# Reordering the routing stage of an attention and mixture-of-experts kernel

### What is the reference?

```python
logits = xf @ gate_w
top_logits, top_idx = jax.lax.top_k(logits, K)
top_gates = jax.nn.softmax(top_logits, axis=-1)
gates = jnp.sum(jax.nn.one_hot(top_idx, E) * top_gates[..., None], axis=1)
h = gelu(jnp.einsum('nd,edh->neh', xf, w1) + b1)
out_e = jnp.einsum('neh,ehd->ned', h, w2) + b2
routed = jnp.einsum('ne,ned->nd', gates, out_e)
shared = gelu(xf @ shared_w1 + shared_b1) @ shared_w2 + shared_b2
return routed + shared
# around it: x = x + layernorm(ffn(layernorm(x)))
```

### Which lines change?

It changes six things. (1) The gates are computed on VectorE after the second block of marks and stored by ScalarE after a gelu, instead of before the counts. (2) The ramps of blocks 9 and 15 are made on VectorE. (3) The low parts of the shared hidden rows, the copies of group 7's outputs and the hot products stand at other places of their engines' streams, with three shared output products ahead of the end of the slots' sum instead of two. (4) The load of b2b waits no longer for the first two gathered rows. (5) The first routed gelu stands ahead of the first two gate rows. (6) In the last stage the measured tiles are spread otherwise, and the gelus of the third late group are no longer one place early.

```diff
+    DVE_RAMPS = (9, 15)
-        measured = beside((0,) * 4 + (1, 2, 2, 1, 1, 1, 1, 1, 3, 3, 3, 1) + (0,) * 8)
+        measured = beside((0,) * 4 + (1, 2, 2, 2, 1, 1, 1, 0, 3, 3, 2, 2) + (0,) * 8)
...
             sp.wait_ge(b2_stored, 16)
-
-            for u in range(2):
-                sp.wait_ge(row_in[u], 16)
             sp.dma_start(b2b[:, :, :].rearrange("p e d -> p (e d)"), b2_dram.rearrange("e d -> (e d)").partition_broadcast(P))\
...
             act.activation(gd[:, :], gd[:, :], ACT.Exp).then_inc(exp_ready, 1)
-            act.wait_ge(gates_ready, 1)
-            act.dma_start(gates_out, picked[:, :, :]).then_inc(gates_stored, 16)
...
+            act_ramps = [b for b in range(2 * NT // HT) if b not in DVE_RAMPS]
             gelu(7, 0)
             gelu(7, 1)
-            ramp(0)
-            ramp(1)
+            for b in act_ramps[:2]:
+                ramp(b)
             gelu(7, 2)
+            act.wait_ge(gates_ready, 1)
+            act.dma_start(gates_out, picked[:, :, :]).then_inc(gates_stored, 16)
+            for b in act_ramps[2:4]:
+                ramp(b)
             gelu(7, 3)
-            for b in range(2, 2 * NT // HT):
+            for b in act_ramps[4:]:
                 ramp(b)
...
+            gelu_e(0, 0)
             gate_row(0)
             gate_row(1)
-            gelu_e(0, 0)
...
-            for n, (what, i, m) in enumerate(places):
-                if what == "h" and i < 2:
+            for what, i, m in places:
+                if what == "h":
                     gelu_c(i, m)
-                if n + 1 < len(places) and places[n + 1][:2] == ("h", 2):
-                    gelu_c(*places[n + 1][1:])
...
             f_out(6, 1)
-            set_gates()
...
+                    if b in DVE_RAMPS:
+                        last = dve.tensor_scalar(hot_a[u][:, i, :], iota_a[:, :], a_f[:, c, t:t + 1], 0.0, ALU.add, ALU.max)
                 last.then_inc(hot_marked, 1)
...
                 mark(b)
-                if b < KS:
-                    hs_lo_part(7, b)
-                if b == 12:
+                if b == 1:
+                    set_gates()
+                if b in (1, 2, 4, 6):
+                    hs_lo_part(7, (1, 2, 4, 6).index(b))
+                if b == 10:
                     f_out(7, 0)
...
             set_owner()
+            f_out(7, 2)
+            f_out(7, 3)
...
             dve.scalar_tensor_tensor(dst[:, :], id_sum[:, :], float(N // 2), id_add[:, :], ALU.add, ALU.add)
-            f_out(7, 2)
-            f_out(7, 3)
...
                 pe.wait_ge(hot_marked, b + 1)
-                pe.wait_ge(hot_ramped, b + 1)
+                if b not in DVE_RAMPS:
+                    pe.wait_ge(hot_ramped, b + 1 - sum(n < b for n in DVE_RAMPS))
...
-            hot_product(0)
-            hot_product(1)
+            for b in range(6):
+                hot_product(b)
             shared_o(7, 0)
-            for b in range(2, 6):
+            for b in range(6, 10):
                 hot_product(b)
             shared_o(7, 1)
-            for b in range(6, 2 * NT // HT):
+            for b in range(10, 13):
+                hot_product(b)
+            shared_o(7, 2)
+            for b in range(13, 2 * NT // HT):
                 hot_product(b)
             pe.matmul(ids_ps[:, 0:2 * IDW], zero_q[:, :], zero_a[:, :], start=False, stop=True).then_inc(ids_full, 1)
-            shared_o(7, 2)
             shared_o(7, 3)
```

More of the change, by code:

```diff
@@ L198, in sandwich_kernel @@
         slot_i, a_i, q_i = (at(n, 143.25 + i / 4, [P, 2, NT], I32) for i, n in enumerate(("slot_i", "a_i", "q_i")))
-        slot_f, owner_f, gates_f = at("slot_f", 134, [P, 2, NT]), at("owner_f", 134.5, [P, NRT]), at("gates_f", 143.75, [P, 2, NT])
+        slot_f, owner_f, gates_f = at("slot_f", 134, [P, 2, NT]), at("owner_f", 134.5, [P, NRT]), at("gates_f", 134.25, [P, 2, NT])
         id_c, id_s, id_d = at("id_c", 133.375, [P, 2, NRT + 2]), at("id_s", 128, [P, NRT + 2]), at("id_d", 128.3125, [P, NRT + 1])
@@ L1170, in top2 @@
                     done(last)
[L1172 to L1179, removed]
             def hs_lo_part(g, m):
@@ L1332, in set_owner, with set_gates @@
                 dve.tensor_scalar(owner[:, :], owner_f[:, :], float(E - 1), None, ALU.min).then_inc(owner_ready, 1)
+            def set_gates():
+                g1, g2 = gates_f[:, 0, :], gates_f[:, 1, :]
+                dve.wait_ge(exp_ready, 1)
+                done(dve.tensor_scalar(g2, gd[:, :], 1.0, None, ALU.add))
+                done(dve.reciprocal(g1, g2))
+                done(dve.tensor_tensor(g2, gd[:, :], g1, ALU.mult))
+                dve.tensor_copy(picked[:, :, 0], g1)
+                dve.tensor_tensor(picked[:, :, 1], g2, g1, ALU.subtract).then_inc(gates_ready, 1)
             def mark(b):
```

### What does the profiler show before the change?

The page is one execution under the profiler, slowest core; times in us unless marked ns, Lnnn a source line. Parts: engine busy times, 40 slices in busy tenths (PEclk is TensorE's granted clock), DMA queues, the critical chain, the costliest instruction groups (busy, mean ns, idle before and its releaser), DMA issues.

```text
span 898.6 us, 14796 instructions
## 1 busy us (share of the span) xinstructions
PE 852.6 (95%) x4510; PEld 717.2 (80%) x4510; DVE 668.3 (74%) x1438; ACT 432.6 (48%) x823; POOL 404.8 (45%) x322
## 2 busy tenths in 40 slices
PE   4999999999999989999999897999999999999985
PEld 3888888878888778788888775888888888988864
DVE  6977989889879887777678598556666566655786
ACT  5235345336242233241323464566666666666564
POOL 1457567576565010000000001558777667762284
PEclk9999999999999999999999998999999999999998
DMA  9228878778749798678433997789789878788999
GB/s 323 99 100 319 291 266 324 267 285 320 259 149 408 293 388 300 250 272 287 176 123 117 377 291 291 189 215 165 144 145 178 190 165 167 144 132 199 377 245 219
DMA packets 88026, 212.30 MB, mean 236 GB/s; under 512 B 11576, under 2 KB 20024, under 8 KB 82576
## 3 DMA queue, kind: packets, MB, share of 16 engines
q1 hardware_dynamic: 63520, 166.61, 51.0%
q0 software_dynamic: 19360, 43.60, 25.9%
q10 hardware_dynamic: 5072, 1.15, 0.9%
HBM read 118.23 MB, written 93.11 MB: 235 GB/s over the span
## 4 chain that ended last, share of the span: by engine, by line
PE 54%; DVE 20%; issue 7%; DMA 7%; POOL 6%; ACT 5%; DVEq 0%; POOLq 0%; SPq 0%; ACTq 0%
PE bank L1669 6%; PE bank L1671 6%; PE bank L1670 6%; DMA f_scratch<-ro,dst 4%; PE bank L1926 3%; PE bank L1928 3%; PE bank L1927 3%; PE bank L1910 3%; PE bank L1911 3%; PE bank L1896 3%; PE bank L1909 3%; DVE rot L977 2%; PE bank L1664 2%; POOL rsn L1546 2%; PE bank L1918 2%
## 5 line engine op out<-in xcount | busy, mean ns | idle before, releaser
L1612 POOL DMA_INDIRECT f_scratch<-ro,dst x71 | 112.5, 1584 | 56.6 <-issue 17.0
L1406 DVE TENSOR_TENSOR ro<-bank,b2b 128x512 f32<-128x512 f32 x71 | 49.1, 692 | 77.3 <-PE bank L1928 62.3
L1604 POOL DMA_INDIRECT xr<-n_scratch,ids x71 | 70.1, 987 | 64.6 <-issue 43.3
L1669 PE MATMUL bank<-wkv_hi,h_hi 128*128 128x512 f32 x248 | 97.2, 392 | 0.0
L1671 PE MATMUL bank<-wkv_hi,h_lo 128*128 128x512 f32 x248 | 96.6, 389 | 0.0
L1670 PE MATMUL bank<-wkv_lo,h_hi 128*128 128x512 f32 x248 | 96.5, 389 | 0.0
L1909 PE MATMUL bank<-we,x_hi 128*128 x284 | 86.3, 304 | 0.4 <-DVE x_lo L1381 0.4
L668 ACT ACTIVATE sq<-kb 128x512 f32<-128x512 f32 x32 | 20.3, 633 | 130.3 <-DVE kb L980 130.3
L1911 PE MATMUL bank<-we,x_lo 128*128 x284 | 80.5, 284 | 0.0
L1910 PE MATMUL bank<-we,x_hi 128*128 x284 | 80.4, 283 | 0.0
L1539 POOL TENSOR_TENSOR acc<-acc,prod 128x512 f32<-128x512 f32 x32 | 57.6, 1799 | 8.7 <-DVE prod L993 8.7
(11 more groups left out here) (247 smaller groups left out, 2496.6 us busy)
## 6 DMA issues: line engine op xcount, KB each, us to landing
xg<-in_X SPq DMA_DIRECT2D x15, 1024.0 KB, 7.5
we<-expert_scratch SPq DMA_DIRECT2D x6, 2048.0 KB, 14.0
w_lo<-in_w SPq DMA_DIRECT2D x16, 512.0 KB, 5.6
expert_scratch<-w_hi SPq DMA_DIRECT2D x16, 512.0 KB, 2.8
expert_scratch<-w_lo SPq DMA_DIRECT2D x16, 512.0 KB, 4.2
q_scratch<-qh SPq DMA_DIRECT2D x8, 1024.0 KB, 3.9
q_scratch<-qb SPq DMA_DIRECT2D x8, 1024.0 KB, 6.1
q_hi<-q_scratch SPq DMA_DIRECT2D x8, 1024.0 KB, 4.9
```

Source lines behind the costliest of these rows:

```text
L1604: pool.indirect_dma_start(xr[u][:, :], None, n3_dram, bass.IndirectOffsetOnAxis(ids[:, i:i + 1], 0)).then_inc(row_in[u], 16)
L1612: pool.indirect_dma_start(f_dram, bass.IndirectOffsetOnAxis(dst[:, i:i + 1], 0), ro[i % NRO][:, :], None, compute_op=ALU.add).then_inc(r_s ...
L1669: pe.matmul(dst, hi(k), w_hi(k), start=(k == 0), stop=False)
```

### How fast was the old version?

| what | us |
|---|---|
| median of 3 runs | 899.52 (898.71 to 900.49) |
| the profiled execution | 900.49 |
| its span | 898.6 |
| TensorE busy | 852.6 (95%) |
| VectorE busy | 668.3 (74%) |
| ScalarE busy | 432.6 (48%) |
| GpSimd busy | 404.8 (45%) |

### What did the forecast say?

VectorE was taken to bound the kernel where the change acts first. Row numbers 0.9 + contention 1.8 - b2b wait 1.2 + last stage 1.0 = 2.5 us slower, so 902.0 us; range 898.8 to 905.0 us.

### Faster or slower?

Change in run time: +0.63%.

The changed kernel took 905.09 us (median of 4 runs, 904.41 to 906.53), the kernel before 899.12 us beside it: ratio 1.0063, interval 1.0047 to 1.0080. Run again on another occasion it took 905.64 us against 898.89 us: ratio 1.0077, interval 1.0050 to 1.0103. So it is about 6 us slower. A ratio compares runs made side by side and can differ a little from the quotient of the two medians; ratios leave out two executions that ran slow, one of 1377.46 us at a granted clock of 0.58 (routing alone changed) and one of 912.65 us (load cut in two).

A forecast was written before the change was run, and what follows sets the result against it.

The forecast's parts named there:

- The load's contention: At the gathers before the routed tiles: the freed 2 MB b2b load competes with them, 3.58 us grows by 1.8 us.
- VectorE's added work: Before the gathers: gates about 1.0 us, eight ramps 1.0 us, less ended waits; row numbers 0.9 us later, unhidden by TensorE.
- the hoped-for end of waits: On VectorE before the row numbers: the 0.65 us hot-product wait and about 0.5 us of split wait may go.
- The wait for b2b: At the first routed output: the load lands sooner, so the 1.22 us wait that stalled the whole pipeline goes.
- The last stage: At the end: last group's gelus stand behind waiting normalizations and VectorE waits for them; an early tile gives part back; plus 1.0 us.

### Why the direction of the prediction was right and its size too small

**Main cause.** The changed kernel is 6 us slower (905.09 against 899.12 us, ratio 1.0063) mainly because the 2 MB load of b2b, freed of its wait, starts 0.44 us ahead of the first gather of rows and holds it up, while TensorE has no work left to cover it. Rows that were in use 3.69 us after their issue with the wait put back took 8.32 us, TensorE idled 8.78 instead of 4.07 us, and with the wait alone put back the ratio fell from 1.0063 and, in a repeat, 1.0077 to 1.0016 (0.9990 to 1.0042). That puts the freed load at about 0.5 to 0.6%, or 4 to 5.5 us, with an uncertainty of some 3 us. The traces agree: counted from the copy of the counts, the first routed rows were transposed 5.9 us later than before (43.23 against 37.33 us). Of that 1.25 us are later row numbers, 0.4 us a later issue of the gather behind them, and 4.3 us the longer time from its issue to the use of its rows (8.32 against 4.06 us).

**It takes both edits.** The load waits for the end of the shared products in any case. In the kernel before two of them stood behind the sum of the slots, and with the guard removed there alone the load started 4.37 us behind the first gather and cost nothing that could be seen (898.11 against 899.83 us, ratio 0.9992, interval 0.9968 to 1.0016). The new order moves one of the two ahead. The load then starts 34.5 instead of 37.6 us behind the counts, and the first gather, held back by the later row numbers, 34.9 instead of 33.3 us: the load has overtaken it.

**The load's contention: the mis-sized term.** The prediction had this mechanism, load against gathers, and estimated that the 3.58 us of a gather would grow by 1.8 us. It grew by 8.27 - 3.58 = 4.7 us, which is 2.9 us more. The forecast was 2.5 us slower in all, 902.0 us, and 6.0 us were measured, at 905.09 us, just above the 905.0 us at which its range ended. In all three traces with such a load the rows landed 0.3 to 0.6 us behind the load, though it was issued only 0.2 to 0.7 us ahead of their gather. Half of the load (1 MB) took 7.3 us to land, all of it 8.4 us, and behind the half the rows were in use after 7.75 us. So the delay didn't follow the bytes in front. In the Trainium skill's page "DMA: Bandwidth & Descriptors", section "Queues, rings and completion order", each DMA engine takes turns among its queues a whole packet at a time. The traces show that both transfers were under way together; which packets went in which turn no run here shows, so why the gather ends only with the load stays open.

**VectorE's added work: right in kind, a little low.** Forecast was that the row numbers come 0.9 us later. They came 33.03 - 31.78 = 1.25 us later behind the counts. The gates cost 1.0 us as estimated, a ramp 0.16 us where 0.13 had been estimated, and what is left says that the hoped-for end of waits gave back about 1 us. That TensorE couldn't hide it was right: even with the load's wait put back it idled 4.07 us ahead of the rows, against none before. Not foreseen was the later store of the gates, for which the gathers wait too: it landed 21.4 us after its issue instead of 10.0, and so just behind the row numbers; the gather went out 1.88 us behind them instead of 1.49.

**The wait for b2b: gone, but worth about 0.2 us and not 1.2.** The forecast took the whole 1.22 us wait of the first routed output as a gain. In the kernel before, TensorE's last product for that output ended only 0.4 us ahead of it:

```profile
567.53 0.40 PE L1928 MATMUL bank<-we,g_lo 128*128 x1
```

With the load freed in the old order, VectorE waited 1.04 us for TensorE at the same place and the output started 49.50 us behind the counts, against 49.52. So two waits ran side by side there, and taking away the one that ended last left the other, 0.2 us shorter. This term was wrong by about 1 us. That the wait "stalled the whole pipeline" isn't borne out either: without it the total moved less than its interval can tell (0.9968 to 1.0016).

**The last stage: not shown.** One microsecond was forecast as a loss from the gelus that stand behind normalizations. VectorE's wait for ScalarE's high parts did grow from 2.6 to 5.9 us, but TensorE's wait for the sums shrank from 4.2 to 2.2 us. With all else alike, the kernel with the changed last stage had a ratio of 1.0016 and the one with the old stage 1.0023, the changed one not the slower. From the transposes of the last row tile to the end it took 91.3 to 94.2 us in the five traces with the changed stage and 92.9 to 94.0 us in the three with the old one. No cost of this part can be seen; one of 1 us is too small for these runs.

**What is left open.** With the load's wait back, about 2 us (0.16 to 0.23%) remain in three kernels with the new routing order, each with an interval that reaches to 1.000 or below. Computing and storing the gates early again brought the row numbers 0.56 us and the first transposes 0.9 us forward, but not the total: 1.0020. The rest may lie in the ramps and the order of products, or in how the routed pipeline takes up after a later start; it wasn't taken apart further. And with half of the load ahead the trace has the rows late, at 7.75 us, while the ratio is only 1.0015 (0.9992 to 1.0038). The load's own 4 to 5.5 us rest on the pair with and without its wait and not on that run.

The sum came out on the right side, but its makeup was wrong. It had 2.9 us too little for the contention, about 0.7 us too little for the row numbers and the store, and 1.0 us too much as the gain from the wait for b2b. Against these stood a full microsecond for the last stage that no run shows. By the traces that makes 3.6 us, near the 3.5 us by which the forecast fell short.

### What carries over to other kernels?

A wait that looks superfluous may keep a large transfer off the critical small one: ahead of removing it, look at when the load would really start, and what is on its way then. That start moves with every reordering of the engine it waits for, so a guard that does nothing in one order (ratio 0.9992 without it) costs 4 to 5 us to lose in another. And work moved forward to fill a stretch no longer covers the latency behind it: here TensorE idled 8.78 us ahead of the rows where it had idled 0.50 us. And the length of a wait is not what its end is worth: ask what the engine would wait for next (1.22 us for b2b hid 1.04 us for TensorE).

### What did the runs show of the hardware that was not expected?

- A gather of 128 rows of 2 KB, 3.6 to 3.7 us from issue to use when free, took 8.15 to 8.32 us behind a 2 MB load and 7.75 us behind a 1 MB load, both issued less than 0.7 us ahead of it. Halving the load hardly helped: beside the gathers the 1 MB took 7.3 us to land and the 2 MB 8.4 to 8.5 us.
- The store of the gates, 32 KB in pieces of 8 bytes, took 10.0 to 13.4 us to land in the three traces in which it went out ahead of the counts, and 21.1 to 21.9 us in the five in which it went out about 12 us behind them. In the changed kernel 402 to 441 GB/s were moved beside it from 528 to 544 us; before, 58 to 167 GB/s from 520 to 528 us.
- During TensorE's idle 8.78 us the granted clock fell to 0.50, which is 1.2 of 2.4 GHz. The windows view of the changed kernel (stretch, its length, busy us and instructions of TensorE, weight loads, VectorE, ScalarE and GpSimd, then the granted clock, the DMA share and GB/s):

```profile
550.00:552.00 2.00, 1.53 (x7) 0.91 (x5) 1.93 (x5) 0.00 (x0) 0.01 (x1) 1.00 0.09 35
...
556.00:558.00 2.00, 0.00 (x0) 0.00 (x0) 0.00 (x0) 0.00 (x0) 0.95 (x1) 0.50 0.94 342
...
562.00:564.00 2.00, 1.53 (x8) 1.14 (x7) 1.57 (x3) 0.66 (x2) 0.00 (x0) 0.50 0.27 106
...
566.00:568.00 2.00, 0.72 (x7) 0.72 (x8) 0.42 (x1) 1.19 (x4) 0.00 (x0) 1.00 0.00 0
```

  At the lower clock the expert products of the first tile started 0.21 us apart (563.29, 563.51, 563.72 us), from 564.97 us on 0.12 us apart. The kernel before met the same drop, to 0.65 and 0.50 from 562 to 566 us, one row tile later.
